# Broadcast loads of node numbers over 128 partitions in place of 125, in a graph network on one core

**Profiler page.** How to read it: one execution, slowest core, us unless ns; L and a number is a source line. 1 busy time by engine, 2 the same in 40 slices (tenths; PEclk the granted TensorE clock), 3 DMA queues, 4 the chain that set the end, 5 groups by cost and what they waited for, 6 DMA issues and landing times.

```text
span 12339.7 us, 218815 instructions
## 1 busy us (share of the span) xinstructions
PE 8546.8 (69%) x56538; PEld 7534.3 (61%) x56539; DVE 6775.2 (55%) x15646; ACT 3712.0 (30%) x7526; POOL 4917.5 (40%) x4705
## 2 busy tenths in 40 slices
PE   4788942877768768744689776877777774666663
PEld 3566622766767667644689766766766664555553
DVE  4566631455454554563255477486585685555555
ACT  0122211404215024033200534434435433333333
POOL 1677774160350531600044053062261352566662
PEclk7555556998999989976799998999999996777776
DMA  9666658864646646605886697796895893444444
GB/s 321 182 192 193 192 99 82 257 175 183 220 137 253 185 144 258 173 27 184 274 248 180 242 306 230 281 312 227 287 313 215 296 293 82 125 126 127 126 126 70
DMA packets 2117821, 2450.15 MB, mean 199 GB/s; under 512 B 656735, under 2 KB 1464721, under 8 KB 2117289
## 3 DMA queue, kind: packets, MB, share of 16 engines
q1 hardware_dynamic: 1606092, 1276.87, 33.9%
q0 software_dynamic: 301504, 974.53, 26.8%
q10 hardware_dynamic: 210077, 197.08, 4.8%
HBM read 1527.16 MB, written 920.68 MB: 198 GB/s over the span
## 4 chain that ended last, share of the span: by engine, by line
PE 29%; DMA 23%; issue 16%; another core or an unknown queue 11%; DVE 8%; ACT 7%; SPq 3%; DVEq 2%; ACTq 1%; POOL 1%; POOLq 0%
PE ps L820 18%; DMA msg_units<-gath 17%; DMA att_units<-big 4%; PE ps L804 2%; PE ps L824 2%; ACT onehot L1073 2%; DVE onehot L1432 2%; SPq L549 1%; ACT gath L1050 1%; PE ps L775 1%; PE ps L784 1%; DVE gath L1439 1%; ACT gath L1089 1%; PE ps L785 1%
## 5 line engine op out<-in xcount | busy, mean ns | idle before, releaser
L706 POOL DMA_INDIRECT gath<-msg_units,unit_at_d x2176 | 2266.2, 1041 | 4391.6 <-DMA msg_units<-gath 3195.9
L820 PE MATMUL ps<-onehot,gath 128*128 128x125 f32 x17408 | 2531.5, 300 | 1026.7 <-issue 380.3
L804 PE MATMUL ps<-big,onehot 125*128 x19584 | 2566.8, 289 | 959.8 <-DVE onehot L1414 559.7
L804 PEld LDWEIGHTS ps<-big,onehot 125*128 125x128 f32 x19584 | 2388.8, 200 | 1140.5 <-issue 1130.0
L820 PEld LDWEIGHTS ps<-onehot,gath 128*128 128x128 f32 x17408 | 2271.1, 209 | 1287.1 <-issue 998.1
L1414 DVE TENSOR_SCALAR onehot<-row_b,part 125x512 f32<-125x512 uint8 x2448 | 1187.2, 486 | 1954.4 <-PE ps L804 1850.9
L1050 ACT ACTIVATE gath<-ps 128x512 f32<-128x512 f32 x2176 | 1297.9, 597 | 1652.2 <-DMA msg_units<-gath 992.9
L1432 DVE TENSOR_TENSOR onehot<-iota,node_d 128x500 f32<-128x500 f32 x2176 | 1464.4, 673 | 182.5 <-issue 157.2
L716 POOL DMA_INDIRECT big<-kv_table,src_at x1088 | 1104.0, 1015 | 921.1 <-DVE gath L1527 396.6
L1446 DVE TENSOR_TENSOR big<-big,ps 128x125 f32 x2448 | 687.4, 281 | 1018.6 <-PE ps L820 761.4
L678 POOL DMA_INDIRECT rec<-big,idx_ring x832 | 965.9, 1161 | 406.5 <-issue 340.5
(11 more groups left out here) (209 smaller groups left out, 9574.8 us busy)
## 6 DMA issues: line engine op xcount, KB each, us to landing
msg_units<-gath SPq DMA_DIRECT2D x2176, 256.0 KB, 8.5
big<-rec SPq DMA_DIRECT2D x1360, 256.0 KB
row_b<-node_row_s ACTq DMA_DIRECT2D x544, 250.0 KB
att_units<-big SPq DMA_DIRECT2D x273, 388.0 KB, 7.4
big<-in_attr_t SPq DMA_DIRECT2D x208, 256.0 KB
rec<-big SPq DMA_DIRECT2D x1, 42640.0 KB, 152.9
big<-rec SPq DMA_DIRECT2D x272, 132.0 KB, 7.3
gath<-msg_units,unit_at_d POOLq DMA_INDIRECT x2176
```

The source lines that it names most:

```text
L706: pool.indirect_dma_start(ring[:, q, :, :].rearrange("p k f -> p (k f)"), None, units, bass.IndirectOffsetOnAxis(ap=unit_at[w][:, g:g + 1] ...
L804: ins = pe.matmul(ps[:, r, c], onehot[0:NT, r, c], big[0:NT, ds(at_[q] + NA * NODES_PAD, D)], start=True, stop=True)
L820: ins = pe.matmul(ps[:, RING + r, 0:NT], ring[:, q, j, 0:D], hots[:, r, j, :], start=j == 0, stop=j == UNIT - 1)
```

**Old kernel.**

| what | value |
|---|---|
| median of 3 runs | 12314.29 us |
| time of the profiled execution | 12341.24 us |
| its span in the profile | 12339.7 us |
| TensorE busy | 8546.8 us (69%) |
| VectorE busy | 6775.2 us (55%) |
| GpSimd busy | 4917.5 us (40%) |
| ScalarE busy | 3712.0 us (30%) |
| DMA queues q1, q0, q10, share of 16 engines' span | 33.9%, 26.8%, 4.8% |
| mean granted TensorE clock | 0.812 |
| chain that ended last, largest shares | TensorE 29%, DMA 23%, issue 16% |

**Task.**

```python
# residual network, 4 times
agg = segment_sum(x[src], dst, N)
h = (1.0 + eps[i]) * x + agg                      # then two linear layers with batch norms
...
# one layer with 64 temporal features for each edge
messages = x[col] @ W_T_w.T + W_T_b + temporal_features @ T_w.T + T_b
aggregated = segment_sum(messages, row, N)
...
# 4 times, with edge features ea
msg = relu(x[src] + ea)
h = x + segment_sum(msg, dst, N)
...
# attention with 8 heads
score = exp(clip((K[src] * Q[dst] / sqrt(dh) * Eh).sum(-1, keepdims=True), -5.0, 5.0))
wV, Z = segment_sum(V[src] * score, dst, N), segment_sum(score, dst, N)
```

**Modification.** In both places the destination is all 128 partitions of `row_b`, and the source is broadcast to 128 instead of 125. The instructions that read `row_b` still read 125 partitions.

```diff
             def attn(n):
 
                 def load_row(i, q):
-                    sp.dma_start(row_b[0:NT, q // RING, q % RING * GSLOTS:(q % RING + 1) * GSLOTS],
-                                 node_bytes["d"][ds((i * Q + q) * GSLOTS, GSLOTS)].partition_broadcast(NT))\
+                    sp.dma_start(row_b[:, q // RING, q % RING * GSLOTS:(q % RING + 1) * GSLOTS],
+                                 node_bytes["d"][ds((i * Q + q) * GSLOTS, GSLOTS)].partition_broadcast(P))\
                       .then_inc(q_row_in[q], 16)
...
                 def load_rows(i, k):
-                    act.dma_start(row_b[0:NT, k, :],
+                    act.dma_start(row_b[:, k, :],
                                   node_bytes[w][ds(i * (2 * Q * GSLOTS) + k * RING * GSLOTS, RING * GSLOTS)]
-                                  .partition_broadcast(NT)).then_inc(row_in[k], 16)
+                                  .partition_broadcast(P)).then_inc(row_in[k], 16)
```

**Predicted.** The prediction took the DMA, uneven over its engines, to pace the building halves, with TensorE the limit afterwards. Gains of 514, 50, 25 and 10 us were summed to 600 us, giving 11,715 us, range 11,580 to 11,960.

**After the run.** New time over old: 0.9543, so faster.

The changed kernel took 11752.35 us, the median of 8 runs (11735.05 to 11772.37); the kernel before, timed beside it, 12312.66 us (12306.23 to 12325.32). The ratio is 0.9543, 95% interval 0.9533 to 0.9554: 560 us less.

What follows compares the result with a forecast made beforehand.

Steps and rivals of the forecast that it cites:

- The imbalance: Building half of a pass: row loads crowd five DMA engines, 8.95 us a lap, near 9.39; spread evenly 6.1 us.
- The new limit: Building half after the change: DMA needs about 6.1 us a lap, so TensorE becomes the limit at 7.5 us.
- The sum for the eight passes: Building halves: each lap 1.89 us shorter, over 34 laps and eight passes 514 us.
- the starts of the passes: First loads of the nine passes land sooner, about 25 us in all.
- The attribute pass: Crowded engines lose 17 packets of 83 ns in each of 68 loads: 96 us at most, 50 counted.
- The attention: Its 512-byte loads ride beside its gathers on engines that are half idle: 10 us gained.

**Why the prediction was right, and what of it was mis-sized.**

**The main cause.** A load of 125 partitions was served by five of the 16 DMA engines, 25 packets each, and those engines held up every store behind them. In the building half of a pass ScalarE may reuse a buffer only when its store of eight groups before has landed, so the stores' landing set the pace. With the loads spread over all engines a 256 KB store lands in 4.6 us instead of 8.5, eight groups take 7.48 us instead of 9.14, and the kernel goes from 12312.66 to 11752.35 us. The numbers that show it: with the loads of the edge passes at 126 partitions (14 engines) it took 11766 us, at 127, a prime (one engine), 17397 us, and at 125 in two transfers of 112 and 13 it took 11778 us; the kernel before took 12325 us beside them. Neither bytes nor the filled partitions can explain that order; the largest divisor up to 16 does. The small packets (under 512 B) that the profile counts differ from those before by +9, -4 and +24 a load in these three kernels and by +11 at 128 partitions. If each engine that serves a load adds one, that is 14, 1, 16 + 13 and 16 engines in place of five. The Trainium skill, page DMA: Bandwidth & Descriptors, section "Why a DMA increments its semaphore by 16 and not by 1", states this rule, with 127 partitions on one engine among its examples; the runs agree with it.

**The imbalance, read from the profile before: right.** The step was that stores were always queued and set the pace while the mean engine was only 73% busy, which an even load can't do; and that in a lap of eight groups 64 store packets at 75 ns and 50 load packets at 83 ns on the fullest engines make 8.95 us, near the lap. The order of the runs above bears it out. One count in it was wrong. The 75 ns came from 37776 packets for 261 stores, 145 a store, but the sum counted only the 128 large ones. With 145 the stores take 5.4 us on each engine and not 4.8, the fullest engines 9.6 us and, spread evenly, each engine 6.7 us. The 9.6 us for the fullest engines are a little more than the lap of 9.39, so sums from a mean packet's time are good to a few per cent only; the choice between five engines and an even load stands. At 127 partitions the same arithmetic, 64 and 254 packets on one engine, gave 25.9 us for a lap, and 25.95 were measured; with all the stores' packets it gives 26.5, so an agreement that close is luck.

**The new limit: right, with a remainder.** I said that TensorE would take over at 7.5 us a lap, from 48 matmuls in 5.70 us; it was 7.48. That the DMA would then need only 6.1 us was too low. It needed 0.977 x 7.48 = 7.3 us, and its engines turned out 98% busy. In the same window, 2100 to 2300 us, the queues of the kernel before are

```profile
q1 hardware_dynamic: 24784, 45.10, 58.2%
q10 hardware_dynamic: 5642, 11.12, 14.5%
```

so an engine's mean work was already 0.727 x 9.14 = 6.6 us a lap; the missing small packets of the stores are most of that step. The rest is the loads' packets, which take 0.242 x 16 x 200 us / 7600 = 102 ns after the change and 82 ns before it, in more packets a load (0.5 us a lap), and slightly longer packets of the stores (0.2 us). When the loads of the changed kernel were cut to 16 partitions, all but the first four of each pass, it gained another 124 us, so the DMA is not off the path altogether.

**The sum for the eight passes: mis-sized.** I counted 1.89 us x 34 laps x 8 = 514 us and 25 us for the starts of the passes. The waits for the first loads fell from 94.8 to 76.5 us, 18 us, and GpSimd's waits for the eight building halves by 468 us, starts included. The error was in the lap before: I took 9.39 us from five laps in a row that were slower than the mean, and 175 groups in 200 us give 9.14, as do the eight passes as a whole. The lap's gain was 1.66 us, and 1.66 x 34 x 8 = 452.

**The attribute pass: mis-sized the other way.** I allowed 96 us at most and counted 50; it fell by 118.7 us. The bound used the 83 ns of a packet from another pass. In the attribute pass before, from 5850 to 6050 us, queue q10 had 2991 packets in 9.9% of 16 engines, 106 ns each, and 17 packets x 106 ns x 68 loads are 122 us. Its stores paced the groups before, and the time of the crowded engines came off in full; halving it had no ground in the profile.

**The attention: nothing.** I counted 10 us. It took 1820 us before and 1822 after, and with the edge passes changed alone the kernel took 11757.56 us. The DMA's mean share was 47% there before, from 10500 to 12000 us, and no wait of VectorE, which reads the 512-byte loads, is put down to one of them.

The errors, 71 us too much in the eight passes and 10 in the attention, 69 too little in the attribute pass, nearly cancel. 600 us were forecast; the two profiled executions differ by 577, the medians by 560. That the total was better than its terms is luck.

**What to carry to other kernels.**

A DMA's mean share can hide full engines. Where transfers are always queued, set the pace and yet the mean is well under one, add up the work of the fullest engine. The packets of a load there are its partitions divided by their largest divisor up to 16; multiply by the time of a packet in that very stretch, and count every packet that this time was averaged over, the small ones too. A count such as 125 or 127 is cured by loading a few partitions more, or by splitting off the remainder. Count laps over a long window rather than over a few in a row, and take the price of a packet from the stage where it is to be saved.

**What the runs showed of the hardware that I had not expected.**

With all 127 packets of a load on one engine, issuing it held the issuing engine's queue: 12.2 us in the median of the 544 issues of the eight passes on ScalarE, against 0.27 us at 125 partitions and 0.35 at 128. A badly shared load can thus stop the compute instructions behind it, even where its data are not needed soon. In the attribute pass of the same run, where a load came every 15.4 us on average and not every 13, the median of 68 issues was only 0.24 us. What decides between the two is not shown.

TensorE stood still for short times, with no wait in the profile, while the DMA engines were 98% busy; at 82%, with most of the loads' bytes left out, it ran 719 matmuls in 80 us without a gap. The standstills lie 64 matmuls or a multiple of it apart, at the turn of the loop over laps, where the next tile numbers are loaded into registers. The queues marked instruction moved only 4 packets from 2100 to 2300 us, in which the weight loads of TensorE stood still 15 times with no wait named, so the profile shows no reload of instructions for most of them. The cause stays open.
